# Two cross attentions over 12,544 context rows: ten heads turned by DMA in both, and the turned context kept in device memory between them

**Profile.** The page is one execution under the profiler, slowest core; times in us unless marked ns, Lnnn a source line. Parts: engine busy times, 40 slices in busy tenths (PEclk is TensorE's granted clock), DMA queues, the critical chain, the costliest instruction groups (busy, mean ns, idle before and its releaser), DMA issues.

```text
span 1912.1 us, 48723 instructions
## 1 busy us (share of the span) xinstructions
PE 1632.2 (85%) x17765; PEld 1136.6 (59%) x17765; DVE 1387.3 (73%) x2857; ACT 1154.2 (60%) x2365; POOL 442.4 (23%) x353
## 2 busy tenths in 40 slices
PE   4888888888888647966999999999999999985798
PEld 2555555555555436843666666666666666664688
DVE  4888888998889743044888888888888888884100
ACT  2777777777777611213767677677677676771222
POOL 2777766777766500000000000000000000000000
PEclk9999999999999766977999999999999999996799
DMA  5565555565554423703433433333334333230376
GB/s 165 129 141 137 134 134 125 138 143 135 139 136 106 98 88 151 242 0 75 81 84 72 77 74 80 86 71 73 80 74 91 71 69 80 55 106 22 129 268 222
DMA packets 508954, 209.34 MB, mean 109 GB/s; under 512 B 465418, under 2 KB 496612, under 8 KB 508644
## 3 DMA queue, kind: packets, MB, share of 16 engines
q1 hardware_dynamic: 508900, 208.61, 43.9%
HBM read 92.83 MB, written 0.13 MB: 49 GB/s over the span
## 4 chain that ended last, share of the span: by engine, by line
PE 52%; DVE 17%; issue 16%; DMA 8%; ACT 4%; POOL 2%; DVEq 1%; SPq 1%; ACTq 0%; POOLq 0%
PE ps_ring L1282 9%; PE ps_s L1332 8%; PE ps_o L1362 8%; PE ps_o L1282 5%; PE ps_s L1239 4%; PE ps_ring L1233 4%; DVE probsT L823 3%; PE ps_o L1233 3%; DMA wout<-in_L_ffn_W_dram 3%; PE ps_o L1465 3%; DMA win<-vals 2%; DVE blkmax L858 2%; DVE vals L823 2%; DVE den L872 2%; PE ps_ring L1270 1%
## 5 line engine op out<-in xcount | busy, mean ns | idle before, releaser
L1282 PE MATMUL ps_ring<-w,ctxT 128*128 128x256 f16 (+1 forms) x1512 | 290.5, 329 | 2.2 <-DVE vals L823 1.4
L858 DVE TENSOR_REDUCE blkmax<-ps_s 128x1 f32<-128x896 f32 x224 | 243.3, 1086 | 38.9 <-PE ps_s L1332 34.4
L823 DVE SCALAR_TENSOR_TENSOR probsT<-ps_ring,probsT 128x384 f16<-128x384 f32 (+1 forms) x406 | 241.6, 609 | 23.3 <-ACT probsT L663 23.2
L855 DVE CUSTOM_DVE_ANT_0 masked_s<-ps_s,mask_add,negprev 128x896 f32<-128x896 f32 x224 | 256.6, 1146 | 0.0
L663 ACT ACTIVATE probsT<-ps_ring 128x384 f16<-128x384 f32 (+1 forms) x406 | 210.8, 537 | 46.7 <-PE ps_ring L1233 45.7
L701 ACT ACTIVATE probs<-ps_s,negcur 128x896 f32<-128x896 f32 x224 | 226.8, 1013 | 8.4 <-DVE negcur L860 8.3
L663 ACT ACTIVATE vals<-ps_ring 128x256 f16<-128x256 f32 (+1 forms) x252 | 121.4, 487 | 158.8 <-PE ps_ring L1282 119.5
L1362 PE MATMUL ps_o<-probsT,vals 128*64 128x128 f16 (+1 forms) x7840 | 208.2, 221 | 9.2 <-DMA probsT<-win 6.3
L1362 PEld LDWEIGHTS ps_o<-probsT,vals 128*64 128x64 f16 (+1 forms) x7840 | 180.7, 105 | 39.0 <-issue 39.0
L1282 PEld LDWEIGHTS ps_ring<-w,ctxT 128*128 128x128 f16 x1512 | 141.6, 98 | 99.0 <-DVE vals L823 2.1
L823 DVE SCALAR_TENSOR_TENSOR vals<-ps_ring,vals 128x256 f16<-128x256 f32 (+1 forms) x252 | 137.5, 554 | 58.3 <-ACT vals L663 54.4
(11 more groups left out here) (317 smaller groups left out, 2811.8 us busy)
## 6 DMA issues: line engine op xcount, KB each, us to landing
ctx_nat<-in_ctx_dram SPq DMA_DIRECT2D x28, 896.0 KB, 4.6
win<-in_L_ffn_W_dram SPq DMA_DIRECT2D x16, 1024.0 KB, 4.9
wout<-in_L_ffn_W_dram SPq DMA_DIRECT2D x16, 1024.0 KB, 7.2
win<-in_L_ffn_W_in_dram SPq DMA_DIRECT2D x8, 1024.0 KB, 5.0
wout<-in_L_ffn_W_out_dram SPq DMA_DIRECT2D x8, 1024.0 KB, 7.3
mask_raw<-in_mask_Bx1xSxS_ik_dram SPq DMA_DIRECT2D x14, 448.0 KB, 3.4
vals<-in_L_xattn_Wkv_dram SPq DMA_DIRECT2D x1, 2048.0 KB, 11.2
probsT<-win SPq DMA_TRANSPOSE x112, 3.5
```

The lines of the kernel that those rows point to most:

```text
L823: dve.scalar_tensor_tensor(out=dst, in0=src, scalar=scale, in1=lead, op0=ALU.mult, op1=ALU.subtract).then_inc(L.ring_free[bank], 1)
L855: dve.tensor_tensor_reduce(masked_s[:, n, :], s, mask_add[:, :], 1.0, negprev[:, h:h + 1], ALU.add, ALU.min, negcur[:, h:h + 1]).then_inc( ...
L858: dve.tensor_reduce(blkmax[:, h:h + 1], s, AX.X, ALU.max).then_inc(L.blkmax, 1)
L1282: ins = pe.matmul(dst, ctxT[:, x, c, t * P:(t + 1) * P], w16[:, c, y, half * w:(half + 1) * w], start=i == 0, stop=i == len(passes) - 1 an ...
```

**Old kernel.**

| | before |
|---|---|
| time, median of 3 runs | 1909.38 us (1905.83 to 1915.31) |
| profiled execution: its own time, and its span | 1913.85 us, 1912.1 us |
| PE, PEld, DVE, ACT, POOL busy | 1632.2, 1136.6, 1387.3, 1154.2, 442.4 us |
| DMA: bytes moved, busy share of 16 engines | 209.34 MB, 43.9% |
| chain that ended last | PE 52%, DVE 17%, issue 16%, DMA 8%, ACT 4%, POOL 2% |

**Reference program.**

```
x0: q, k, v = 16 heads of 16 columns of (query @ Wq + bq, ctx @ Wk + bk, ctx @ Wv + bv)
    scores = q k^T / sqrt(16), where(mask == 0, -1e12); out = (softmax(scores) v) @ Wo + bo
x1: q, k, v = 16 heads of 64 columns of xn @ Wq, xn @ Wkv;  mem = heads of ctx @ Wm   [12544 x 1024]
    k = concat(k, mem); v = concat(v, mem)          # the same mem is key and value
    out = softmax(q k^T / 8) v @ Wo + bo
x = x + x0(layernorm(x), ctx, ctx, mask); x = x + attn0(layernorm(x)); x = x + experts0(layernorm(x))
x = x + x1(layernorm(x), ctx);            x = x + attn1(layernorm(x)); x = x + experts1(layernorm(x))
```

**Modification.** In x1 the same ten heads as in x0 are now split by GpSimd and turned by DMA, with the semaphores of x0. `weighted` runs in x1 in the periods 6, 0, 1 and 2 of a half block in place of 4, 6, 0, 2. The key transposes of x1 go by up to two tiles in one DMA (4 in place of 7 a half block, into a contiguous destination, for which `vals` is laid out by half), and its projections lie in the periods 2 to 5 in place of 2 to 6. x0 stores every `ctxT` block (two fp16 parts, 0.92 MB) in device memory; x1 loads it from there and no longer turns the context.

```diff
--- before.py
+++ after.py
@@ -37,12 +37,13 @@
-    def __init__(self, name, head_dim, feature_cols, masked, crossbar, sent, sem):
+    def __init__(self, name, head_dim, feature_cols, masked, crossbar, kept, sent, way, sem):
         self.name = name
...
         self.crossbar = crossbar
+        self.kept = kept
         self.sent = sent
@@ -66,12 +67,9 @@
         self.scores = sem(name + "_scores")
-        self.asked = sem(name + "_asked") if crossbar or sent else None
-        self.lead = sem(name + "_lead") if sent else None
-        self.split = sem(name + "_split") if sent else None
-        self.sent_in = [sem(f"{name}_sent_in{i}") for i in range(5 if sent else 0)]
+        self.lead, self.split, self.sent_in, self.blocks_sent = way
         self.keys_in = sem(name + "_keys_in") if crossbar else None
-        self.blkmax = sem(name + "_blkmax")
+        self.blkmax = None if masked else sem(name + "_blkmax")
         self.negmax = sem(name + "_negmax")
@@ -83,7 +81,7 @@
     def context_groups(self):
-        return [("context", c, r) for c in range(DC) for r in range(2)]
+        return [] if self.kept else [("context", c, r) for c in range(DC) for r in range(2)]
@@ -94,7 +92,8 @@
-        tiles = {2: (0,), 3: (1, 2), 4: (3,), 5: (4, 5), 6: (6,)}
+        tiles = {2: (0, 1), 3: (2, 3), 4: (4, 5), 5: (6,)} if self.crossbar else \
+            {2: (0,), 3: (1, 2), 4: (3,), 5: (4, 5), 6: (6,)}
         return (1 if h < HEADS // 2 else 0), tiles.get(h % (HEADS // 2), ())
@@ -160,7 +159,7 @@
             return self.sent_at(b - 1, h + HEADS)
-        return b * len(self.sent) + sum(1 for x in self.sent if x <= h)
+        return b * len(self.sent) + (self.blocks_sent * len(self.sent) + sum(1 for x in self.sent if x <= h))
@@ -315,10 +314,14 @@
         RING = (ps_ring[:, 0:512], ps_ring[:, 512:1024], ps_o[:, 512:1024])
-        L0 = Cross("x0", 16, 512, True, False, (0, 1, 2, 3, 4, 8, 9, 10, 11, 12), sem)
-        L1 = Cross("x1", 64, 1024, False, True, (), sem)
+        sent = (0, 1, 2, 3, 4, 8, 9, 10, 11, 12)
+        way = (sem("pair_lead"), sem("pair_split"), [sem(f"pair_turned{i}") for i in range(5)])
+        L0 = Cross("x0", 16, 512, True, False, False, sent, (*way, 0), sem)
+        L1 = Cross("x1", 64, 1024, False, True, True, sent, (*way, NBLK), sem)
+        ctx_stored = sem("ctx_stored")
+        kept_ctxT = nc.dram_tensor("kept_ctxT", [NBLK, P, 2, DC, BLK], FP16, kind="Internal").ap()
         kT_half = [w[:, :, :, :].rearrange("p a b c -> p (a b c)").bitcast(FP16)[:, 0:8 * BLK]
-                   .rearrange("p (h k) -> p h k", h=8) for w in (win, wout)]
+                   .rearrange("p (t h k) -> p t h k", t=TILES, h=8) for w in (win, wout)]
@@ -349,13 +352,23 @@
+        def half_of_keys(L, half, tiles):
+
+            first = (half * TILES + tiles[0]) * L.cols
+            return vals[:, first:first + len(tiles) * L.cols]
+
         def natural_group(L, half, t, part):
+            if L is L1:
+                return half_of_keys(L, half, (t,)).rearrange("p (h part d) -> p h part d", part=2, d=L.dv)[:, :, part, :]
             units = L.cols // L.dv // 2
...
-            unit = head // 8 * 16 + 8 + head % 8 if L is L0 else head
+            if L is L1:
+                at = head % 8 * 2 * L.dv
+                return half_of_keys(L, head // 8, (t,))[:, at + parts.start * L.dv:at + parts.stop * L.dv]
+            unit = head // 8 * 16 + 8 + head % 8
             at = t * 2 * L.cols + unit * 2 * L.dv
@@ -372,6 +385,7 @@
         pool_asked = sem("pool_asked")
+        sp_asked = sem("sp_asked")
@@ -447,6 +461,17 @@
+            def ctxT_store(L, b, place):
+
+                for g in L.last_in_banks(L.context_groups()):
+                    bank, seq = place(g)
+                    sp.wait_ge(L.ring_free[bank], seq)
+                    sp.sem_inc(sp_asked, 1)
+                sp.dma_start(kept_ctxT[b], ctxT[:, :, :, :]).then_inc(ctx_stored, 16)
+
+            def ctxT_load(L, b):
+                sp.dma_start(ctxT[:, :, :, :], kept_ctxT[b]).then_inc(L.ctx_in, 16)
+
             def mask_load(b):
@@ -456,34 +481,33 @@
-                for t in tiles:
-                    bank, seq = place(("natural", half, t))
+                for g in L.last_in_banks([("natural", half, t) for t in tiles]):
+                    bank, seq = place(g)
                     sp.wait_ge(L.ring_free[bank], seq)
-                    sp.sem_inc(L.asked, 1)
-                    at = t * 2 * L.cols + half * L.cols
-                    sp.dma_start_transpose(kT_half[half][:, :, t * P:(t + 1) * P],
-                                           vals[:, at:at + L.cols]).then_inc(L.keys_in, 16)
+                    sp.sem_inc(sp_asked, 1)
+                sp.dma_start_transpose(
+                    kT_half[half][:, tiles[0]:tiles[-1] + 1, :, :].rearrange("p t h k -> p (t h) k"),
+                    half_of_keys(L, half, tiles)).then_inc(L.keys_in, 16)
...
                 sp.wait_ge(L.split, L.sent_at(b, h))
-                sp.sem_inc(L.asked, 1)
+                sp.sem_inc(sp_asked, 1)
                 if h >= 8 or kind != "first":
                     sp.wait_ge(L.pv, L.weighted_by(b, h - 8))
-                    sp.sem_inc(L.asked, 1)
+                    sp.sem_inc(sp_asked, 1)
                 sp.dma_start_transpose(probsT[:, h % 8, :, :].rearrange("p a (t q) -> p (a t) q", q=P),
...
-                for h in range(half * 8 + 2, half * 8 + 8):
+                for h in range(half * 8 + 2, half * 8 + 6):
                     if with_keys:
                         transpose_keys(L, 1 - half, L.natural_at(h)[1], lambda g: L.at(b, g))
-                    if h - 2 in L.sent:
+                    if L.masked or h % 8 in (2, 3):
                         transpose_probs(L, b, h - 2, kind)
-                for h in range(half * 8 + 6, half * 8 + 8):
-                    if h in L.sent:
-                        transpose_probs(L, b, h, kind)
+                for h in range(half * 8 + (4 if L.masked else 2), half * 8 + 5):
+                    transpose_probs(L, b, h, kind)
@@ -491,19 +515,27 @@
                 stream_half(L, b, 0, kind, L.crossbar)
-                if kind in ("first", "body"):
+                if kind in ("first", "body") and not L.kept:
                     bank, seq = L.at(b, L.context_groups()[-1])
...
                     ctx_load(L, b + 2)
+                if kind != "final":
+                    if L.kept:
+                        ctxT_load(L, b + 1)
+                    else:
+                        ctxT_store(L, b + 1, lambda g: L.at(b, g))
                 stream_half(L, b, 1, kind, L.crossbar and kind != "final")
...
-                bank, seq = L.at_first(L.context_groups()[-1])
-                sp.wait_ge(L.ring_full[bank], seq)
-                ctx_load(L, 1)
+                if not L.kept:
+                    bank, seq = L.at_first(L.context_groups()[-1])
+                    sp.wait_ge(L.ring_full[bank], seq)
+                    ctx_load(L, 1)
+                    ctxT_store(L, 0, L.at_first)
                 if L.crossbar:
-                    transpose_keys(L, 0, range(TILES), L.at_first)
+                    for h in range(10, 14):
+                        transpose_keys(L, 0, L.natural_at(h)[1], L.at_first)
                 stream_block(L, 0, "first")
@@ -531,7 +563,8 @@
             after(sp, "la.out_ps")
-            ctx_load(L1, 0)
+            sp.wait_ge(ctx_stored, NBLK * 16)
+            ctxT_load(L1, 0)
             load("x1big")
@@ -611,7 +644,7 @@
                 if kind != "first" or place >= 5:
-                    pool.wait_ge(L.sent_in[place % 5], (b * 2 + (place >= 5)) * 16)
+                    pool.wait_ge(L.sent_in[place % 5], (b * 2 + (2 * L.blocks_sent + (place >= 5))) * 16)
                     pool.sem_inc(pool_asked, 1)
@@ -723,6 +756,9 @@
                                    ACT.Exp).then_inc(L.corr, 1)
+                if ("context", 0, 0) in groups:
+
+                    act.wait_ge(ctx_stored, b * 16 + 16)
                 context(L, [(g, L.at(b, g)) for g in groups if g[0] == "context"])
@@ -1314,7 +1350,7 @@
                     if h % 8 == 0:
-                        pe.wait_ge(L.keys_in, 16 * TILES * (b * 2 + (h // 8 + 1)))
+                        pe.wait_ge(L.keys_in, 16 * 4 * (b * 2 + (h // 8 + 1)))
                 elif h >= 2:
@@ -1326,11 +1362,11 @@
                 passes = 1 if L is L0 else 2
-                k = kT_half[h // 8][:, h % 8, :] if L.crossbar else kT[:, x % 4, :]
                 for t0, t1 in RANGES:
...
                         ins = pe.matmul(ps_s[:, 1024 * n + t0 * P:1024 * n + t1 * P], q16[:, h, i, :],
-                                        k[:, t0 * P:t1 * P], start=i == 0, stop=i == passes - 1)
+                                        kT_half[h // 8][:, t0:t1, h % 8, :] if L.crossbar
+                                        else kT[:, x % 4, t0 * P:t1 * P], start=i == 0, stop=i == passes - 1)
                 ins.then_inc(L.scores, 1)
```

(6 more changed lines are left out.)

**After the run.** The kernel now needs 2.2% more time.

| | before | after |
|---|---|---|
| time, median | 1912.14 us (4 runs) | 1953.49 us (4 runs, 1944.63 to 1957.88) |
| ratio after to before, 95% interval | | 1.0215 (1.0167 to 1.0262) |
| span of the profiled execution | 1912.1 us | 1950.1 us |
| x0, first to last row maximum | 44.8 to 653.1 us | 45.1 to 657.7 us |
| x1, first to last row maximum | 892.6 to 1711.1 us (818.5) | 887.4 to 1747.2 us (859.8) |

The change makes the kernel slower by 2.2%. Of the 38 us between the spans, x0 with its stores has 4, the stretch between the attentions gives back 10 (x1 starts with no context to turn and with fewer key transposes; no run takes the two apart), x1 costs 41 and what follows 2.

The account below looks back on a forecast made before the run. TensorE alone would give 50.1 us a block, about 1780 us; a queue ring of about 54 us a block, 1840 us. Between them, a gain of 6 us a block (84 us) was taken: 1825 us predicted, range 1770 to 1875.

Parts of the forecast that it names:

- TensorE loses 7.7 us a block for ten heads and 1.5 us for the context: Second cross attention: TensorE sets the pace; 9.2 us less takes a block from 59.3 to 50.1 us, about 1780 us.
- GpSimd has the time, 31 us a block: Second attention: GpSimd's work per block is that of the first, 365 us for about 12 blocks, and fits.
- A ring over the queue may bind, at about 27 us a half block: Second attention: transposes share one ordered queue with keys; 54 us a block, 70 us gained in all, 1840 us.
- the forecast's own prices: Ring of a half block: projections some 6 us, landing 1.5 us after the transfer, a weighted sum about 1.3 us.
- the 26.8 that I summed: Half-block ring, given as about 27 us: keys 8.0, probabilities 10.0, projections 6, landing 1.5, weighted sum 1.3 us.
- The overlap may make it better than the ring, 6 us a block gained: Second attention: queue overlap uncertain between TensorE's bound and the ring; gain put at 6 us a block, 84 us.
- The strongest way to slower: the transposes run at 131 GB/s: Second attention: keys and probabilities take 14 and 17.5 us, ring over 40 us a half, time above 2150 us.
- The chance of 0.05 for slower: Whole kernel: chance given to a slowdown, beside 0.91 for faster and 0.04 for within 0.5%.
- Stores in the first attention cost up to 5 us: First attention: storing the context adds 0.9 MB a block with the queue at 0.57; nothing to 5 us.

**Why the prediction was wrong.**

The forecast was 1825 us, and the time is 1953 us. The main cause of the slowdown is a ring over SyncE's queue in the second attention: the transposes of the probabilities share one ordered queue with those of the keys, the eighth lands 19.7 us after the first is issued, and 11.2 us of work behind it, mostly TensorE's, must be done before the queue can start again: 30.9 us a half block (eight heads of a block of 896 rows) where TensorE alone had needed 29.6. With all heads of the second attention given back to TensorE and the weighted sums in their old places, the kernel took 1884.9 us (0.9868 of before); with the weighted sums in their new places, 1871.2 us (0.9775). So the ten heads on the queue cost 4.4% of the time of before, and the other parts of the change (kept context, key transposes by two tiles, new places of the weighted sums) had gained 2.2%.

- *TensorE loses 7.7 us a block for ten heads and 1.5 us for the context.* The second term was about right: with the heads given back, and so with the context gone and the keys turned by two tiles, the block went from 59.3 to 58.0 us. The first term never reached the time. TensorE's busy time fell from 765 to 657 of 800 us, which is 56.7 to 50.7 us a block: 6.0 of the 9.2 us were freed, at a mean granted clock of 0.93 in place of 1.00, and no run shows how much of the difference the clock is. The rest is waiting.
- *GpSimd has the time, 31 us a block.* Right, though 365 us for 12 blocks are 30.4 us each; in x1 it was 27.6. With its work cut to a seventh (the rest of the split left out) x1 was 2 us shorter of 860, and the whole kernel stayed at 1.0172 (1.0148 to 1.0197) of before.
- *A ring over the queue may bind, at about 27 us a half block.* The mechanism was right and is the one that the trace shows; its size was the step that failed: 30.9 us measured. Two things were off. (a) The rate: I took 229 GB/s from one stretch of 2 us of the first attention; with keys and probabilities back to back the queue moved 207 GB/s over 18 us (1213.5 to 1231.5 us), so eight transposes (3.67 MB) landed after 19.7 us, not after 16.0 + 1.5. (b) The wait: I let the ninth transpose close the ring, with one weighted sum of 1.3 us and 6 us behind it. It is the eighth that closes it, with three weighted sums, two sets of scores, a turned head, the factors, two projections and their copies behind it, 11.2 us in all. By the forecast's own prices, with the 3.0 us that the trace of after has from one weighted sum to the next added to its 7.3, that path would have been 17.5 + 10.3 = 27.8 us, 1.0 us above the 26.8 that I summed; the other 3.1 us are 2.2 us of landing and 0.9 us of work behind. The forecast went on with 27 us; 3.9 us more in each of 28 half blocks make 108 of the 128 us missed.
- *The overlap may make it better than the ring, 6 us a block gained.* This took another 14 us off the forecast, without a row behind it. A ring in program order is a lower bound on the period, like TensorE's busy time; the larger of the two counts, not a value between them, and the block measured 61.7 us.
- *The strongest way to slower: the transposes run at 131 GB/s.* They did not, and that rate was misread: it comes from a stretch in which the DMA engines were busy only 0.68 of the time. The sign turned at a much smaller error: the ring had 29.6 less 26.8 = 2.8 us a half block of room, and 4.1 us were missing. The chance of 0.05 for slower did not look at that.
- *Stores in the first attention cost up to 5 us.* Right: 4.3 us. The stretch between the attentions gave back 10 us, which the forecast had not counted.

What shows the ring to be the cause is that it answers to a change of what stands ahead of the wait. One probability transpose fewer there, with two more heads a half block for TensorE to turn, took 2.5 us off a half block (30.9 to 28.4 us, 1883.1 us in all); half the data in each of them (their low parts left out of the computation) with the same number of DMAs took 3.3 us off (27.6 us, 1856.9 us in one run). The places of the weighted sums did no harm without the queue (28.4 us a half block). TensorE's clock is not the main cause: in the half block followed here it fell to 0.50 and 0.75 (of 2.4 GHz) in the 4 us after a stretch in which TensorE was busy 1.4 of 4 us, but that is ahead of the awaited landing, and in the 11 us behind it the granted clock was 1.00:

```profile
1220.00:1222.00 2.00, 0.51 (x3) 0.10 (x1) 1.97 (x4) 1.11 (x3) 1.92 (x2) 1.00 1.14 216
1222.00:1224.00 2.00, 0.90 (x26) 0.93 (x28) 0.56 (x2) 1.10 (x2) 0.58 (x1) 0.90 1.13 213
1224.00:1226.00 2.00, 2.00 (x24) 1.28 (x21) 0.00 (x0) 0.00 (x0) 0.00 (x0) 0.50 1.10 209
1226.00:1228.00 2.00, 2.00 (x13) 1.49 (x12) 1.20 (x2) 0.59 (x2) 0.00 (x0) 0.75 0.97 186
...
1232.00:1234.00 2.00, 2.00 (x42) 1.58 (x37) 0.17 (x1) 0.00 (x0) 1.92 (x2) 1.00 1.08 183
1234.00:1236.00 2.00, 2.00 (x49) 1.64 (x47) 1.97 (x4) 1.73 (x4) 0.66 (x1) 1.00 0.88 362
1236.00:1238.00 2.00, 2.00 (x41) 1.61 (x40) 1.43 (x3) 0.75 (x2) 1.00 (x2) 1.00 0.00 0
```

(These are stretches of 2 us of the kernel after: PE, PEld, DVE, ACT and POOL busy, then clock, DMA share, GB/s.) In four half blocks, though, the clock was low behind the landing too, as here, where the landing was at 1106.2 us:

```profile
1108.00:1110.00 2.00, 2.00 (x8) 1.35 (x7) 0.58 (x1) 0.00 (x0) 1.24 (x1) 0.50 0.84 315
```

A set of scores took 1.61 us there in place of 0.86, and the work behind the landing 12.7 us in place of 11.2: 1.5 us in each of the four, 6 us in all. The rows say one thing more: in a half block the DMA engines are full for about 20 us (23 with the context load), and then empty for 7 to 11. The mean share of 0.77 looks harmless and is an average over the two.

What stays open: how far issue and data each limit the transposes. Halving the data of the probabilities gave 3.3 of the 4.4 us that data alone would have given, and the DMA engines were then no longer full while SyncE issued without a pause, so issue has a part; no run changed the issues alone. The second attention took 41 us longer (859.8 us in place of 818.5). Its 26 half blocks at 30.9 us in place of 29.6 explain about 32 of them, and five longer ones (31.9 to 33.9 us) the other 10: 6 are the low clock above, and about 3 are a later landing in the three near its start (20.5 to 21.2 us after the first issue in place of 19.7), whose cause was not tested.

**What to carry to other kernels.**

Before work is moved to a queue that already carries a transfer on the path, write the ring down: from the first issue, through every entry ahead of the one that is waited for, to the work that lets the first issue happen again. The larger of ring and engine time is the forecast. If the sum comes near the present period, the chance of a slowdown is not small: here 26.8 us were summed against 29.6, and 30.9 were measured. An average DMA share below one says nothing about it. Find the entry that is waited for, and count of the queue's entries only those ahead of it. Two useful changes and one harmful one can hide behind one verdict: here the kept context, the key transposes by two tiles and the new places, without the ten heads, were worth 2.2%.

**What the runs showed of the hardware.**

A VectorE instruction on a handful of values can wait for GpSimd. The copy of 128x8 values into `negprev` took 161 ns while GpSimd was idle, and up to 1798 ns beside GpSimd's split. The instructions on `negprev`, first of before, then of after (ns: smallest, median, largest):

```profile
L871 DVE COPY negprev<-negcur x14: 160/161/164, 1108.1 to 1492.7; 128x8 f32<-128x8 f32 x14
```
```profile
L896 DVE SCALAR_TENSOR_TENSOR negcur<-blkmax,negprev x102: 158/160/1768, 1102.5 to 1496.5; 128x1 f32<-128x1 f32 x102
...
L907 DVE COPY negprev<-negcur x13: 158/1790/1798, 1115.9 to 1486.9; 128x8 f32<-128x8 f32 x13
```

The longest values are near the 1.88 us of one GpSimd subtraction. With GpSimd's split cut to a seventh, the largest were 216 and 172 ns. The Trainium skill, SBUF — State Buffer, section "Who interferes with whom", says that a VectorE instruction with two SBUF inputs contends with a GpSimd instruction that reads SBUF, and that a copy in a two-port mode and GpSimd block one another for the whole instruction. The trace agrees, with 1790 ns for the copy beside a GpSimd instruction of 1.88 us. VectorE's large instructions here have one input in PSUM and kept their times (1085 ns for the maximum, 1086 before). With GpSimd's split cut to a seventh the second attention was 2 us shorter, so it cost next to nothing while the ring bound.

DMA transposes from SBUF to SBUF ran at 207 GB/s over 18 us, with a busy share of 1.11, when keys and probabilities followed one another (203 to 216 GB/s in most stretches of 2 us). The Trainium skill, DMA: Bandwidth & Descriptors, section "Latency and other measured facts", gives 261 GB/s for a non-contiguous and about 350 to 400 GB/s for a contiguous DMA transpose. Where keys and probabilities followed one another with nothing else on the queue, no stretch came near that, and the measured rate decides.
